# Four clears in place of 52, a table stored once, and expert sums formed on TensorE

**Profiler page.** One profiled execution on the slowest core, in us unless ns is written; L12 is line 12 of the kernel. 1 busy time (PEld: TensorE's weight loads), 2 busy tenths in 40 slices (PEclk: granted clock), 3 DMA queues, 4 the chain that ended last, 5 costly groups with the idle time before them and its releaser, 6 DMA issues. The chain is left out here.

```text
span 2778.1 us, 49420 instructions
## 1 busy us (share of the span) xinstructions
PE 2120.4 (76%) x10310; PEld 1620.8 (58%) x10311; DVE 1889.0 (68%) x5294; ACT 939.2 (34%) x2244; POOL 1481.3 (53%) x1278
## 2 busy tenths in 40 slices
PE   4487887787786178999997777888778885679990
PEld 2465655665564156777775345555555554479990
DVE  5587888888888453333543947888988887654446
ACT  0022222222221042222233216777777771113232
POOL 0288888888887301777630017777777760025540
PEclk8587888888887586999998788999999998679995
DMA  7567777777777621223123547777777773532225
GB/s 253 128 90 103 121 109 111 108 116 114 108 120 98 136 94 51 41 70 72 37 87 105 180 144 219 209 206 214 214 205 213 220 197 110 185 114 70 70 66 190
DMA packets 257866, 368.03 MB, mean 132 GB/s; under 512 B 36662, under 2 KB 199493, under 8 KB 257477
## 3 DMA queue, kind: packets, MB, share of 16 engines
q0 software_dynamic: 109808, 194.70, 35.1%
q1 hardware_dynamic: 128021, 141.48, 16.7%
q10 hardware_dynamic: 19904, 30.41, 3.1%
HBM read 250.65 MB, written 115.83 MB: 132 GB/s over the span
## 5 line engine op out<-in xcount | busy, mean ns | idle before, releaser
L991 POOL DMA_INDIRECT sum_tab<-Vs,spot x416 | 662.8, 1593 | 175.2 <-issue 103.7
L2412 POOL DMA_INDIRECT KV<-kv_tab,iS x448 | 446.8, 997 | 157.3 <-issue 129.9
L897 PE MATMUL psV<-XN,Bs 128*128 x832 | 301.6, 466 | 98.6 <-issue 92.3
L2613 PE MATMUL psO<-msg,hot 128*128 128x264 f32 x896 | 238.8, 412 | 91.5 <-DVE agg L2527 68.7
L897 PEld LDWEIGHTS psV<-XN,Bs 128*128 128x128 f32 x832 | 149.1, 216 | 224.7 <-issue 217.0
L2600 PE MATMUL psQ<-Qs,hotT 128*128 x904 | 235.1, 400 | 47.5 <-issue 28.4
L2613 PEld LDWEIGHTS psO<-msg,hot 128*128 128x128 f32 x896 | 169.8, 199 | 143.3 <-issue 117.8
L966 ACT COPY Vs<-psV 128x512 f32<-128x512 f32 x208 | 121.7, 585 | 317.2 <-PE psV L897 169.7
L2600 PEld LDWEIGHTS psQ<-Qs,hotT 128*128 128x128 f32 x904 | 164.5, 197 | 105.6 <-issue 83.2
L1378 POOL DMA_INDIRECT ST<-h_tab,src x192 | 182.9, 953 | 58.5 <-issue 58.5
L907 PE MATMUL psR<-fall,same 128*128 128x1 f32 x832 | 144.3, 308 | 67.0 <-DVE same L751 67.0
(11 more groups left out here) (593 smaller groups left out, 4322.5 us busy)
## 6 DMA issues: line engine op xcount, KB each, us to landing
lowB<-low_tab SPq DMA_DIRECT2D x30, 512.0 KB
sum_tab<-zeros ACTq DMA_DIRECT2D x52, 256.0 KB, 3.0
kb_room<-key_rows SPq DMA_DIRECT2D x104, 128.0 KB, 3.6
parts<-sum_tab SPq DMA_DIRECT2D x20, 640.0 KB
ye_tab<-Ye SPq DMA_DIRECT2D x20, 640.0 KB, 3.5
Y<-ye_tab SPq DMA_DIRECT2D x20, 640.0 KB
lowB<-sort_tab SPq DMA_DIRECT2D x23, 384.0 KB, 6.3
keyB<-sort_tab SPq DMA_DIRECT2D x22, 384.0 KB
```

Source lines behind the costliest of these rows:

```text
L897: ins = nc.tensor.matmul(psV[:, r % 2, x, :], Bs[:, q % 2, 2 * h + x, :], XN[:, bass.ds(t, 1), :].rearrange("p a d -> p (a d)"), start=Tru ...
L991: pool.indirect_dma_start(out=sum_tabs[k], out_offset=bass.IndirectOffsetOnAxis(ap=spot[:, s, u:u + 1], axis=0), in_=Vs[:, j % VR, :], in_ ...
L2412: pool.indirect_dma_start(out=KV[:, s, u, :], out_offset=None, in_=kv_tab, in_offset=bass.IndirectOffsetOnAxis(ap=iS[:, s, u:u + 1], axis= ...
L2613: ins = nc.tensor.matmul(psO[:, x // 2, 0:AW], hot[:, QU * slot + x, :], msg[:, (k - 1) % 2, x, :, :].rearrange("p h c -> p (h c)"), start ...
```

**Starting point.**

- median of 3 runs: 2781.28 us (2776.77 to 2782.31)
- the profiled execution: 2779.93 us, of which its span is 2778.1 us
- TensorE busy: 2120.4 us (76%), mean granted clock 0.859 of full speed
- VectorE busy: 1889.0 us (68%)
- ScalarE busy: 939.2 us (34%)
- GpSimd busy: 1481.3 us (53%)
- DMA: 368.03 MB, mean 132 GB/s

**Task.**

```python
x = x + gnn0(layernorm(x), src, dst, edge_weight, ...)       # weighted sum over 50000 edges, dense, tanh, dense
x = x + ffn0(layernorm(x), W_gat, ..., W1, b1, W2, b2, ...)   # a graph attention picks 2 of 4 experts per node
x = x + gnn1(layernorm(x), src, dst, W_qkv, b_qkv, ...)       # attention over the edges, 8 heads
x = x + ffn1(layernorm(x), gate_w, ..., w1, b1, w2, b2, ...)  # 2 of 16 experts per node
```

```python
for ei in range(NUM_EXPERTS):
    hh = gelu(x @ W1[ei] + b1[ei])
    out = out + g[..., None] * (hh @ W2[ei] + b2[ei])
```

**Modification.** Three edits.

1. In `items_phase` each of the four tables is cleared with one DMA whose source, `zeros`, is repeated 13 times along a broadcast dimension. The semaphore `blank` counts 4 DMAs and not 52.
2. `items_phase` no longer stores XN to `xn_tab`. The table is written in the experts' phase before anything reads it.
3. In `add_experts_phase` TensorE forms X plus the biases in PSUM: an identity matmul of X and the matmul of gates and b2 into the same bank. ScalarE copies the sum back over X (`lay_shift` now goes by tiles), and VectorE's first expert waits for that copy; its addition of `shift` is gone, and a piece of the pipeline has 6 instructions in place of 7. ScalarE copies the first 256 columns of the projection to `Qs`, and GpSimd adds the bias there, tile by tile. The load of b2 is issued ahead of the first load of expert outputs.

```diff
                         act.wait_ge(nulled, 1)
                         for k in range(NTAB):
-                            for z in range(ZP):
-                                act.dma_start(sum_tabs[k].rearrange("(p z j) f -> p z (j f)", p=P, z=ZP)[:, z, :], zeros[:, :]).then_inc(blank, 16)
+                            act.dma_start(sum_tabs[k].rearrange("(p z j) f -> p z (j f)", p=P, z=ZP),
+                                          zeros[:, :].unsqueeze(1).broadcast_to([P, ZP, SUM_ROWS // P // ZP * D])).then_inc(blank, 16)
                         for g in range(3, NG):
                             root(g)
...
                         sp.wait_ge(goals_s, 1)
...
-                        for g in range(NG):
-                            sp.wait_ge(normed, (g + 1) * GT)
-                            sp.dma_start(table_rows(xn_table)[:, group(g), :], XN[:, group(g), :]).then_inc(stored, 16)
-                        sp.wait_ge(stored, 16 * NG)
                         sp.wait_ge(k_out, 64)
...
                     def _(pool):
...
-                        pool.wait_ge(blank, 16 * NTAB * ZP)
+                        pool.wait_ge(blank, 16 * NTAB)
...
                         def body(b):
...
                 b2s, gS, gT = sb("b2s", [E0, D]), sb("gS", [P, NT, E0]), sb("gT", [E0, NT, P])
-                shift = sb("shift", [P, 3, GT, D])
...
-                PIECE = E0 + 3
+                PIECE = E0 + 2
...
                 with nc.Block() as block:
+                    @block.gpsimd
+                    def _(pool):
+                        pool.wait_ge(w_in, 32)
+                        for t in range(NT):
+                            pool.wait_ge(queries, t + 1)
+                            nc.gpsimd.tensor_tensor(Qs[:, t, :], Qs[:, t, :], bb[:, 0:D], ALU.add).then_inc(queries_out, 1)
+                        pool.wait_ge(queries_out, NT)
+
                     @block.sync
                     def _(sp):
...
                             for e in range(E0):
                                 sp.dma_start(Y[:, g % 2, e, :, :], table_rows(ye_tab[e])[:, g * GT:(g + 1) * GT, :]).then_inc(y_in[g % 2], 16)
+                        sp.dma_start(b2s[:, :], f0_b2).then_inc(b2_in, 16)
                         load(0)
-                        sp.dma_start(b2s[:, :], f0_b2).then_inc(b2_in, 16)
                         load(1)
                         sp.dma_start(wp[:, :, :], w_dram.rearrange("(k p) n -> p k n", p=P)).then_inc(w_in, 16)
...
                                     if e:
                                         dve.wait_ge(weighed, (g * E0 + e - 1) * GT + t % GT + 1)
+                                    else:
+                                        dve.wait_ge(shifted, t + 1)
                                     v.scalar_tensor_tensor(X[:, t, :], Y[:, g % 2, e, t % GT, :], G[:, e, t:t + 1], X[:, t, :], ALU.mult, ALU.add).then_inc(weighed, 1)
                                     yield
                             for t in tiles(g):
-                                dve.wait_ge(shifted, t + 1)
                                 dve.wait_ge(weighed, (g * E0 + E0 - 1) * GT + t % GT + 1)
-                                v.tensor_tensor(X[:, t, :], X[:, t, :], shift[:, g % 3, t % GT, :], ALU.add).then_inc(summed, 1)
-                                yield
-                            for t in tiles(g):
-                                dve.wait_ge(summed, t + 1)
                                 v.bn_stats(st[:, t, :], X[:, t, :]).then_inc(row_st, 1)
                                 yield
...
                             elif g == 1 and t == g * GT:
...
-                            v.tensor_tensor(Qs[:, t, :], psP[:, t % 2, 0:D], bb[:, 0:D], ALU.add)
                             v.tensor_tensor(pr[:, g % 2, t % GT, :], psP[:, t % 2, 512:512 + KN], bb[:, D:PN], ALU.add).then_inc(evacuated, 1)
                         v.tensor_copy(gS[:, :, :], G[:, :, :].rearrange("p e t -> p t e")).then_inc(gates, 1)
...
                             if t >= 2:
                                 pe.wait_ge(shifted, t - 1)
-                            nc.tensor.matmul(psA[:, t % 2, 0:D], gT[:, t, :], b2s[:, :], start=True, stop=True).then_inc(biased, 1)
+                            nc.tensor.matmul(psA[:, t % 2, 0:D], ident[:, :], X[:, t, :], start=True, stop=False)
+                            nc.tensor.matmul(psA[:, t % 2, 0:D], gT[:, t, :], b2s[:, :], start=False, stop=True).then_inc(biased, 1)
...
                         def turn_rows(g):
...
                             if t >= 2:
                                 pe.wait_ge(evacuated, t - 1)
+                                pe.wait_ge(queries, t - 1)
                             for a0, a1, spot in ((0, D, 0), (D, PN, 512)):
                                 for k in range(2):
...
                     @block.scalar
                     def _(act):
-                        def lay_shift(g):
-                            for t in tiles(g):
-                                act.wait_ge(biased, t + 1)
-                                if g >= 3:
-                                    act.wait_ge(summed, t - 3 * GT + 1)
-                                a.copy(shift[:, g % 3, t % GT, :], psA[:, t % 2, 0:D]).then_inc(shifted, 1)
+                        def lay_shift(t):
+                            act.wait_ge(biased, t + 1)
+                            a.copy(X[:, t, :], psA[:, t % 2, 0:D]).then_inc(shifted, 1)
+
+                        def lay_queries(t):
+                            act.wait_ge(projected, t + 1)
+                            a.copy(Qs[:, t, :], psP[:, t % 2, 0:D]).then_inc(queries, 1)
...
                         def root(g):
...
                             t1 = min(4 * b + 4, NT)
                             a.copy(gT[:, 4 * b:t1, :].rearrange("e t p -> e (t p)"), psA[0:E0, b % 2, 0:(t1 - 4 * b) * P]).then_inc(gates_s, 1)
-                        for g in range(3):
-                            lay_shift(g)
+                        for t in range(3 * GT):
+                            lay_shift(t)
                         root(0)
                         root(1)
                         for g in range(NG):
                             lay_rows(g)
-                            if g + 3 < NG:
-                                lay_shift(g + 3)
+                            for i in range(GT):
+                                if g:
+                                    lay_queries((g - 1) * GT + i)
+                                if g + 3 < NG:
+                                    lay_shift((g + 3) * GT + i)
                             if g + 2 < NG:
                                 root(g + 2)
+                        for t in tiles(NG - 1):
+                            lay_queries(t)
```

More of the change, by code:

```diff
@@ L223, in _, with items_phase @@
                             c.seq(v.tensor_scalar(tile[:, :], iota_free[:, :], iota_part[:, :], None, op))
-        def items_phase(srcI, dlI, wI, tile_row, key_rows, nbrU, dlN, tile_u, goal_rows, zeros, XN, xn_table):
+        def items_phase(srcI, dlI, wI, tile_row, key_rows, nbrU, dlN, tile_u, goal_rows, zeros, XN):
             ctx, sb, ps, sem = phase()
@@ L257, in items_phase @@
                 x_in = [sem(f"x_in{g}") for g in range(NG)]
-                row_st, stats, rooted, inverse, normed, stored = (sem(n) for n in ("row_st", "stats", "rooted", "inverse", "normed", "stored"))
+                row_st, stats, rooted, inverse, normed = (sem(n) for n in ("row_st", "stats", "rooted", "inverse", "normed"))
                 group = lambda g: slice(g * GT, (g + 1) * GT)
@@ L1750, in add_experts_phase @@
                 stored, kv_stored = [sem("stored0"), sem("stored1")], [sem("kv_stored0"), sem("kv_stored1")]
-                b2_in, w_in, gates, gates_t, gates_s, biased, shifted, weighed, summed, row_st, stats = (
-                    sem(n) for n in ("b2_in", "w_in", "gates", "gates_t", "gates_s", "biased", "shifted", "weighed", "summed", "row_st", "stats"))
+                b2_in, w_in, gates, gates_t, gates_s, biased, shifted, weighed, row_st, stats = (
+                    sem(n) for n in ("b2_in", "w_in", "gates", "gates_t", "gates_s", "biased", "shifted", "weighed", "row_st", "stats"))
                 rooted, inverse, normed, turned, columns, projected, evacuated = (
@@ L1757, in add_experts_phase @@
                 GB = -(-NT // 4)
-                PIECE = E0 + 3
+                PIECE = E0 + 2
                 low16 = pr[0:IUN, 1, 0, 0:D].bitcast(F16)
-                lows_t, lows, lows_out = sem("lows_t"), sem("lows"), sem("lows_out")
+                lows_t, lows, lows_out, queries, queries_out = (sem(n) for n in ("lows_t", "lows", "lows_out", "queries", "queries_out"))
                 with nc.Block() as block:
+                    @block.gpsimd
[5 more added lines that the diff above has]
+                        pool.wait_ge(queries_out, NT)
                     @block.sync
@@ L2969, in bass_gnn_moe_kernel @@
```

(2 more changed lines are left out.)

**Predicted.** The clears' byte movement and stores were taken to bound the first phase, VectorE then TensorE the experts' phase. First two edits -22 us, third +2, sum -20: 2761 us, range 2751 to 2774.

**Effect.** Run time went down by 0.55%.

The changed kernel takes **2764.04 us** (median of six runs, 2758.52 to 2768.71) against 2781.66 us for the kernel before: a ratio of 0.9945, 95% interval 0.9929 to 0.9961. The prediction said 2761. The profiled execution took 2764.05 us with a span of 2762.1 us, 16.0 less than before; where those 16 us come from is read stage by stage.

The account below looks back on a forecast made before the run.

Parts of the forecast that it names:

- Free at 47.5: First phase: ScalarE finishes issuing the four clears at 47.5 us, between bounds of 26.4 and 60.7.
- the wait of 1.5: First phase: VectorE's 16.55 us wait for ScalarE's square root shrinks to 0 to 2.9 us, taken as 1.5.
- the 15: First phase: four clears instead of 52 gain 15 us up to VectorE reaching the goals' store.
- Rival (b): First phase: ScalarE stays held by the clears until near 59.5 us; 2773 us in all, chance 0.12.
- (c) to (e): Clears slower: half rate, 2766 (chance 0.07); a third, 2803 (0.03); 0.4 to 0.45, gain and loss cancel (0.04).
- The half rate: Clears: if neighbouring partitions met on one port, they would move at half rate, 74 us, ending at 100.
- The 0.5 us for loads beside the clears: Start of the next phase: its loads lose 0.5 us by running beside the last clears.
- -6 and +2.9 as ends: Experts' phase: third edit's effect is -6.0 us with TensorE at 2.4 GHz, +2.9 at 1.2 GHz.
- TensorE is later: transposes from 1549.2: Experts' phase at 1.2 GHz: transposes start at 1549.2, projections at 1565.5 instead of 1561.97, +3.5 us.
- the 0.38 of the two switches: TensorE, experts' phase: switching between matmuls over 4 and 128 rows costs 0.38 us per tile.
- The later terms: Experts' phase: first projection loop +2.1 us, next loop -2 (at best -3.4), tail -0.7.
- Rival (a): Experts' phase gains: TensorE keeps 2.4 GHz through the first tiles, -6 us there; 2753 us in all, chance 0.17.

Follow-up runs that it names:

- e6: Kernel before with only the four large clears, the first store of normalised rows kept; ratio 0.9959.
- e5: Changed kernel with the fourth clear issued late, in the same moment as the goals' store; ratio 0.9936.
- e5b: Changed kernel with the fourth clear issued only after the goals' store has landed; ratio 0.9938.
- e7: Kernel before with only the first store of normalised rows removed, the 52 clears kept; ratio 0.9949.
- e3: Changed kernel with ScalarE's first two square roots of the experts' phase moved between its last copies of X; ratio 0.9913.
- e11: Changed kernel with the two roots moved between the copies and the fourth clear issued in the scatter's own phase; ratio 0.9909.
- e4: Changed kernel with the shift added on VectorE as before; of the third edit only the queries' move to ScalarE and GpSimd remains; ratio 0.9934.
- e12: Changed kernel with the two roots moved and queries evacuated by VectorE as before; of the third edit only the sum on TensorE; ratio 0.9957.

**Why the prediction was right, and where not.**

- **First edit: right.** Free at 47.5 was 46.3, the wait of 1.5 was 1.63, the goals' store at 55.9 was 56.22. The step behind it held as well: the four issues were to take 0.4, 3.7, 9.3 and 9.3 us and took 0.61, 2.39, 8.80 and 9.72, the third and the fourth about one transfer's time each. As a gain of its own, without the second edit, the 15 did not hold: the first load moved by 10.4 (e6). Rival (b), ScalarE held, did not occur. Nor did (c) to (e): the clears moved 353 GB/s and were over at 63, the time predicted. The half rate for which the prediction named the Trainium skill (SBUF — State Buffer, "Door 1: The DMA port swizzle") did not show: 353 GB/s against 368 for the 52 pieces.
- **Second edit: one term mis-sized.** The landing of the goals' store was taken as 4.6, from bounds of 3.5 and 7; it took 7.2, since clears issued ahead of it were still moving (4.0 beside a clear issued in the same moment in e5, 2.5 and 2.7 with none in e5b and e7). The 0.5 us for loads beside the clears did not occur. First load 64.78 instead of 62.1; first scatter 20.2 us earlier instead of 22.
- **Third edit: the sign right, the size not.** +2 was predicted, with -6 and +2.9 as ends; the profile has +4.75 and the average of four is +4.0. Two steps failed. "TensorE is later: transposes from 1549.2" left out that the norm needs ScalarE's root, which the change leaves behind 15 copies that now wait for TensorE (2.86 us, gone in e3, where the clock gives about 3 more). The prediction had called ScalarE idle and not read its order. And a tile at 1.2 GHz cost 2.30 us, not 2.1: the prediction took the 0.38 of the two switches as the same at both levels, and the measured tile less its matmuls of 0.85 and 0.875 leaves 0.58. The five sums of the second set took 11.34 instead of 10.5. In the first set luck hid this: it was reckoned at the low level throughout, 15 x 2.1 = 31.5, and took 31.2, since three tiles ran at the high level. With the sums done 0.7 earlier than reckoned these make the first projection 6.5 us late in its phase, where +3.5 stood.
- The later terms came near their sizes, not all for the reason given. A step of the first loop of projections takes 3.83 us against 3.41, +0.42 for a predicted 0.43. Yet from the first projection to the next seam the loop grew by 1.1 and not by 2.1: three such steps lie in it, its first step grew by 0.16 only, and one evacuation of 0.33 is gone from its end. The next loop takes 16.70 us against 19.21, -2.5 for -2. The prediction took VectorE for the bound there and GpSimd for what limits the gain; but 16.70 is TensorE's pace, for in e3 the loop behind it, in which VectorE adds no experts, takes 16.70 us too. The tail gained 0.4 for 0.7. With the 6.5 above these make the +4.75. GpSimd's additions took 0.72 us where 0.3 to 0.7 was estimated.
- Rival (a), the experts' phase gains at the high level, did not occur in the changed kernel, whose level fell in the fourth tile; e3 and e11 show a part of it. With the roots moved their phases are 4.2 and 1.3 us shorter than before and shorter than all four of the old stream: in these two profiles it is the order of the roots that makes the third edit a loss. By an estimate, a level that falls as early as in e5 would leave 149.47 - 6.1 = 143.4 us even so, and no gain.
- **The sum** of -20 came out as -16.0 in the profiles and -17.6 in the medians. Of the gap of 4 in the profiles, 1.8 us come from the first two edits and 2.75 from the third, less 0.5 won in phases that no edit touches.

**What to carry to other kernels.**

When a step is made to depend on an engine that was idle, read that engine's program order too: what stands behind the new wait waits with it, and moving two small instructions gave back a pause of 2.9 us and, with the clock, 6. A bulk transfer that nobody waits for can still set the landing of small ones issued beside or behind it; here moving it helped only where what ran beside it in the new place wasn't waited for either. Work moved to GpSimd relieves VectorE by less than it takes away: in e4 the additions beside VectorE's took back nearly all that the evacuations had saved (19.16 us for the loop against 19.21).

**What the runs showed of the hardware.**

- A store of 224 KB landed in 2.5 to 2.7 us alone, in 4.0 beside a clear issued with it, and in 7.2 with clears still moving that were issued ahead of it (7.5 in e12); for loads that VectorE waits 3.2 us for it waited 7.43 and 9.24 beside one.
- GpSimd additions of 0.72 us lengthen VectorE's additions by about 0.4 us each (0.42 in the rows of e4); in one case of the changed kernel GpSimd's took 1.39 us instead, and VectorE's six the 2.45 of undisturbed ones (timeline below). VectorE's statistics, which read one tile, kept their time: four of them took 1.39 us beside a GpSimd addition in the changed kernel and 1.39 without:

```profile
1578.26 2.45 DVE L1805 SCALAR_TENSOR_TENSOR X<-Y,G,X 128x256 f32<-128x256 f32 x6
...
1579.91 1.39 POOL L1762 TENSOR_TENSOR Qs<-Qs,bb 128x256 f32<-128x256 f32 x1 [1.59 <-ACT Qs L1911]
```

- In the same stream, TensorE's granted level fell 9 to 14 us into the phase, and the phase varied by 5.2 us with it. What decides the moment stays open; it wasn't tried. A tile of sums, an identity matmul and one over 4 rows, took 1.25 us at 2.4 GHz and 2.30 at 1.2.
- From the first scatter to the experts' phase, which no edit touches, the twelve profiles took 1389.9 to 1399.0 us. Differences of one or two microseconds between two profiles can be read only within a phase.
